# Loads, folds, evictions and matmul order moved inside a four-layer attention and expert kernel

## The chip, the cores and the metric

One core of a Trainium2 chip runs the whole program. The metric is device time in microseconds (us) of one execution. Engines are named as the profile names them: PE is TensorE (matrix products), PEld its weight loads, DVE is VectorE, ACT is ScalarE, POOL is GpSimd, SP is SyncE, which issues most DMAs here.

## What is computed

Four layers act on x [2, 1024, 256] float32, 2048 tokens in all. Cut to what this change touches:

```python
# layers 0 and 2: attention, 16 heads of 64, one shared key and value head
xn = layernorm(x, g)
q, k, v = xn @ Wq, (xn @ Wkv)[..., :64], (xn @ Wkv)[..., 64:]
# layer 2 only: q, k = l2norm(q) * q_scale, l2norm(k) * k_scale
# layer 2 only: the bias of a head depends on i - j, by a small network over 1024 positions
h = silu(ln(pos @ w0 + b0, g0))
h = silu(ln(h @ w1 + b1, g1))
bias = (h @ w2 + b2)[i - j + n - 1]
out = softmax(causal(q @ k.T + bias)) @ v @ Wo

# layers 1 and 3: 8 experts, top 2 of a softmax, and a shared expert for all tokens
y = sum over 2 of w * ((leaky(x @ w_gate[e]) * (x @ w_up[e])) @ w_down[e])
y = y + (leaky(x @ sw_gate) * (x @ sw_up)) @ sw_down

# second half of each layer: top 1 of 16 experts with capacity; top 2 of 8 experts (layer 1);
hmid = gelu(x @ w1[e].T + b1[e])          # layer 1, F = 512
y = hmid @ w2[e].T + b2[e]
# product keys (layer 2); top 1 of 8 experts (layer 3)
```

## The kernel before

Tokens are 16 tiles of 128 (`NT`). The program is a straight row of phases; each is a `with Phase` block with its own semaphores and tiles, and ends in a barrier of all engines. Within a phase each engine has its own instruction stream. `pipeline(eng, n, unroll, (lag, fn), ...)` writes it: in iteration i it calls each `fn` in the order listed, for tile i - lag; `unrolled` writes the same order without a loop. Engines meet through `Steps`, named counts on a semaphore: `wait_ge(s.sem, s.after("xT", t))` waits until step "xT" of tile t is done.

The phases that matter here, with the names that the change touches:

- `setup` (L161) loads x on SP and waits for it (L170, L171), while POOL makes constants. `null_phase` then loads the mask and the null key and value (L505 to L508) and prepares the mask, for layer 0 and again for layer 2.
- `qkv_phase` (layers 0 and 2). SP loads weights; ACT and DVE fold the layer norm's gain into them (`wf`, L312, and `wnull`, L354 to L374) before anything else. Then per tile: `moments` and `normalised` on DVE, two transposes on PE (`ps_x`), their copy by ACT (`xnT`, L323), products of 1168 columns in three PSUM banks b0, b1 (512 columns each) and b2 (144). ACT evicts b0 (L329), DVE b1 and b2 (`results`, L408). In layer 2 (`normal`) q and k are normalised: ACT squares (`sq`, L335), DVE reduces (`norms`, L413), ACT takes the root (`nr`, L340), POOL scales q (`qn`, L476), PE transposes it (`ps_t`, L300), ACT copies it out (`qo`, L344). In layer 2 x itself is first gathered: POOL fetches two rows a token (L1002), DVE adds them (`combine`, L1011).
- `route_phase` is the router, once for each expert layer. Per tile: `turned` (PE transposes, L1193), `xT_out` (ACT), `logits` (PE and DVE), per group of four tiles `choose`, `ranks`, `slots` (DVE and PE), after which POOL scatters rows to their slots (L1165). With a shared expert (first halves of layers 1 and 3) `gate_up`, `down`, `hidden`, `hundredth` and `y_out` follow `AHEAD` = 10 tiles behind the logits, and all 16 turned tiles are kept (`RING`). `finish` (DVE) computes slot positions once all tiles are done. SP also loads the weights of the next phase's experts (`experts.load`, L1830).
- The second router of layer 1 also holds `BiasTable`, the small network for layer 2's bias. Its stages are spread over the router's tiles by `bias_table(t, u)` on PE, ACT and DVE: first layer t = 1 to 4, `second_product` (PE, L2126) at t = 5, then `second_layer` (DVE, L2094), `root`, `normalise`, `silu`, `turn`, `turned_half`, `last_product`, `last_bias` at t = 6 to 11. SP stores the table of 16 x 1152 (L2046).
- `kept_experts_phase` (layer 1's second experts, 39 slot tiles). SP loads 128 rows a tile (`load`, L1875, a ring of four), POOL copies the tile's expert weights (`ws`, L1902), PE turns the rows (L1915), multiplies by w1 (`hidden`, `ps_h`, L1924), ACT applies GELU (`hT`, L1947), PE multiplies by w2 (`outputs`, `ps_y`, L1933), DVE adds the bias (L1969), SP stores (L1879). PE's order in an iteration is transposes(t), outputs(t - 2), hidden(t - 1). In the same phase one POOL DMA (L1890) writes the bias table out once for each partition, 8 MB in `bias_by_partition`.
- `core_phase` of layer 2 reads that copy. `product_key_phase`: SP loads `wq` and eight blocks of keys into a tile that POOL clears first (`zeroed`); PE waits for all of it before its first transposes.

Of the kernel before, what the change touches and what calls it, by code (L numbers as in the profile page):

```python
# [29 lines left out]
P = 128  # L30
# [130 lines left out]
def setup(nc, pool, c, x_in):  # L161

    with Phase(nc, pool) as ph:
        loaded, zeroed = ph.sem(), ph.sem()
        made = ph.sem()
        block = ph.stack.enter_context(nc.Block())

        @block.sync
        def _(sp):
            sp.dma_start(c["x"][:], x_in.rearrange("b (t p) d -> p (b t) d", p=P)).then_inc(loaded, 16)  # L170
            sp.wait_ge(loaded, 16)  # L171
# [15 lines left out]
def qkv_phase(nc, pool, c, att, g, wq, wkv, null_bias, q_scale=None, k_scale=None, clear=None, gather=None, yg=None):  # L187
# [9 lines left out]
    with Phase(nc, pool) as ph:  # L197
# [38 lines left out]
        act_r = ph.steps("b0 v")  # L236
        dve_r = ph.steps("b1 b2")
# [27 lines left out]
        def _(pe):  # L265
# [3 lines left out]
            pe.wait_ge(folded, 2 * KD)  # L269

# [7 lines left out]
            def products(t, u):  # L278
                pe.wait_ge(act_x.sem, act_x.after("xnT", t))
                for m, (lo, hi) in enumerate(banks):  # L280

                    if m == 0:
                        pe.wait_ge(act_r.sem, act_r.after("b0", t - 1))
                    else:
                        pe.wait_ge(dve_r.sem, dve_r.after(f"b{m}", t - 1))
# [21 lines left out]
        def _(act):  # L307
            for s in (act_0, act_x, act_r, act_s, act_n, act_t):
                s.open(act)
            act.wait_ge(weights, 16 * len(loads))  # L310
            for k in range(KD):
                act.activation(wf[:, k, 0:NULL], w[:, k, :], ACT.Copy, scale=gcol[:, k:k + 1]).then_inc(folded, 1)  # L312

            def root(t, u):
                act.wait_ge(dve_0.sem, dve_0.after("moments", t))

                act.wait_ge(dve_1.sem, dve_1.after("rstd", t - 4))
                act.activation(sd[:, u, :], mv[:, u, 1:2], ACT.Sqrt, bias=c["eps"][:, 0:1]).then_inc(act_0.sem, 1)

# [5 lines left out]
            def results(t, u):  # L325
# [3 lines left out]
                act.activation(raw[:, u, 0:BANK], ps_q[:, 0:BANK], ACT.Copy).then_inc(act_r.sem, 1)  # L329
                act.wait_ge(dve_r.sem, dve_r.after("b2", t))  # L330
                act.activation(att["v"][:, bass.ds(t, 1), :], raw[:, u, V:V + DH].unsqueeze(1), ACT.Copy).then_inc(act_r.sem, 1)
                if normal:
                    act.wait_ge(act_r.sem, act_r.after("b0", t))
# [17 lines left out]
        def _(dve):  # L351
            for s in (dve_0, dve_1, dve_r, dve_n, dve_k, dve_t):
                s.open(dve)
            dve.wait_ge(weights, 16 * len(loads))  # L354

            if normal:
                dve.tensor_scalar(ktab[:, 1, :], ktab[:, 0, :], 8.0, None, ALU.mult).then_inc(tabled, 1)
                dve.wait_ge(tabled, 1)
                dve.tensor_tensor(ktab[:, 0, :], ktab[:, 1, :], ktab[:, 3, :], ALU.mult).then_inc(tabled, 1)
            else:  # L360
                dve.memset(ktab[:, 0, :], DH ** -0.5).then_inc(tabled, 1)
                dve.memset(ktab[:, 1, :], DH ** -0.5).then_inc(tabled, 1)
            dve.wait_ge(tabled, 2)
            dve.tensor_tensor(ktab[:, 2, :], ktab[:, 1, :], att["nk"][:], ALU.mult).then_inc(tabled, 1)
            dve.wait_ge(tabled, 3)
            for k in range(KD):
                dve.tensor_tensor(wnk[:, k].rearrange("p (h n) -> p h n", n=DH),
                                  w[:, k, 0:INNER].rearrange("p (h n) -> p h n", n=DH),
                                  ktab[:, 2, :].unsqueeze(1).to_broadcast([P, H, DH]), ALU.mult).then_inc(tabled, 1)
            dve.wait_ge(tabled, 3 + KD)  # L370
            dve.tensor_reduce(wnull[:], wnk[:].rearrange("p k (h n) -> p k h n", n=DH), AX, ALU.add).then_inc(tabled, 1)
            dve.wait_ge(tabled, 4 + KD)
            for k in range(KD):
# [115 lines left out]
def null_phase(nc, pool, c, att, null_kv, mask, k_scale=None):  # L489


    with Phase(nc, pool) as ph:
# [11 lines left out]
        def _(sp):  # L504
# [3 lines left out]
            if normal:  # L508
                sp.dma_start(ks[:], row(k_scale, DH)).then_inc(loaded, 16)
# [2152 lines left out]
```

## Time and profile before

| | us |
|---|---|
| median of 3 runs (lowest, highest) | 3140.67 (3137.79, 3150.18) |
| the profiled execution, and its span | 3143.92, 3142.2 |
| PE busy, DVE busy, ACT busy, POOL busy | 2531.5, 1590.1, 1317.3, 939.2 |

Phases that the change touches, from the first to the last instruction in the timeline (us from the start of the span):

| phase | from | to | long |
|---|---|---|---|
| setup, null of layer 0 | 0.84 | 17.27 | 16.4 |
| projections, layer 0 | 18.20 | 144.62 | 126.4 |
| router with shared expert, layer 1 | 926.92 | 1040.39 | 113.5 |
| (expert phase of layer 1's first half) | 1041.41 | 1114.56 | 73.2 |
| second router and bias table, layer 1 | 1115.52 | 1226.22 | 110.7 |
| kept experts, layer 1 | 1233.14 | 1444.43 | 211.3 |
| projections, layer 2 | 1454.85 | 1615.27 | 160.4 |
| product keys | 2222.06 | 2641.73 | 419.7 |
| router with shared expert, layer 3 | 2642.52 | 2748.80 | 106.3 |

A row of the timeline gives start, duration, engine, source line, operation with the tile written and the tiles read, and in brackets the idle time ahead of it with what ended that. Busy shares of the whole span say little here, since phases have different limits; each edit is read in its own phase. The time between the end of a phase and the start of the next is the barrier and whatever ended without a row.

### The profile page before, as it was taken

How to read it: one execution, taken by the hardware profiler on the slowest of the kernel's cores; microseconds unless marked ns; L12 is line 12 of the kernel's file. 1: busy time of each engine (PE TensorE's matmuls, PEld its weight loads, DVE VectorE, ACT ScalarE, POOL GpSimd, SP SyncE). 2: the span in 40 equal slices, each digit the busy share in tenths (PEclk: the TensorE clock that was granted, in tenths of full speed). 3: DMA queues.
4: the chain of work that ended last, by engine and by line, in shares of the span. 5: the costliest groups of instructions: out<-in, count | busy, mean ns of one | idle time of the engine just before them, and what ended most of it. 6: DMA issues, size and time to landing. Idle time of an engine off the chain costs nothing. (4 is left out here: it accounts for less than half of the span.)

```text
span 3142.2 us, 56143 instructions
## 1 busy us (share of the span) xinstructions
PE 2531.5 (81%) x16442; PEld 2062.9 (66%) x16472; DVE 1590.1 (51%) x4387; ACT 1317.3 (42%) x3132; POOL 939.2 (30%) x1173
## 2 busy tenths in 40 slices
PE   4799999987877944784779999998599997783696
PEld 2477777767776833673447777777477776772685
DVE  3366666545115354113866666664478885425111
ACT  2365666743221421222445666674244442152221
POOL 0132333312014445342433333321233331344002
PEclk9999999997897966997989999999799998895898
DMA  7022121202663364211111222210200001144585
GB/s 260 30 69 81 62 90 61 89 17 116 232 202 95 103 214 145 82 52 53 32 58 67 75 77 75 77 61 15 77 1 1 0 0 56 49 137 177 191 308 186
DMA packets 150616, 296.57 MB, mean 94 GB/s; under 512 B 24918, under 2 KB 110166, under 8 KB 144320
## 3 DMA queue, kind: packets, MB, share of 16 engines
q1 hardware_dynamic: 136112, 254.53, 23.7%
q0 software_dynamic: 14352, 40.22, 4.2%
q8 instruction: 71, 1.16, 0.2%
q14 instruction: 81, 0.66, 0.1%
HBM read 240.25 MB, written 64.56 MB: 97 GB/s over the span
## 5 line engine op out<-in xcount | busy, mean ns | idle before, releaser
L787 DVE CUSTOM_DVE_ANT_0 prob_l<-ps_l,bias_l,nsn 128x1024 f32<-128x1024 f32 (+3 forms) x256 | 276.8, 1081 | 113.5 <-DVEq L786 66.5
L787 DVE CUSTOM_DVE_ANT_0 cur_sb<-ps_h,bias_s,nsn 128x128 f32<-128x128 f32 (+3 forms) x256 | 139.8, 546 | 241.4 <-DVEq L786 240.9
L862 ACT ACTIVATE prob_l<-prob_l,nmax 128x1024 f32<-128x1024 f32 (+3 forms) x256 | 252.1, 985 | 2.4 <-DVE nmax L787 2.0
L718 PE MATMUL ps_l<-khi,stage 128*128 128x512 f32 (+3 forms) x512 | 241.3, 471 | 10.3 <-POOL stage L691 10.3
L682 POOL COPY nsn<-nsn 128x4 f32 (+1 forms) x128 | 23.9, 187 | 715.5 <-DVE diff L804 572.3
L724 PE MATMUL ps_pt<-ident_sb,prob_l 128*128 128x128 f32 x1664 | 231.3, 276 | 5.3 <-ACT cur_sb L846 2.3
L846 ACT ACTIVATE cur_sb<-ps_pt 128x128 f32<-128x128 f32 (+3 forms) x256 | 110.9, 433 | 268.3 <-PE ps_pt L724 268.2
L691 POOL TENSOR_TENSOR stage<-qo,stage 64x256 fp32r<-64x256 f32 x256 | 200.6, 783 | 46.5 <-POOLq L690 46.5
L724 PEld LDWEIGHTS ps_pt<-ident_sb,prob_l 128*128 128x128 f32 x1664 | 186.4, 141 | 29.6 <-ACT cur_sb L846 13.8
L287 PE MATMUL ps_q<-wf,xnT 128*128 128x512 f32 (+1 forms) x384 | 150.8, 547 | 52.2 <-ACT xnT L323 52.2
L2248 POOL TENSOR_TENSOR ss<-simx,sim 128x4096 f32<-128x4096 f32 x16 | 113.3, 7084 | 240.9 <-DVE simx L2396 240.9
L1648 ACT ACTIVATE hT<-ps_h,mlp_ws 128x128 f32<-128x128 f32 x312 | 88.9, 368 | 223.0 <-PE ps_h L1621 223.0
L718 PE MATMUL ps_l<-klo,stage 128*128 128x512 f32 (+3 forms) x512 | 181.2, 354 | 0.0
L1002 POOL DMA_INDIRECT yg<-slot_outputs,slot x96 | 99.7, 1039 | 226.9 <-PEq L88 198.3
L287 PEld LDWEIGHTS ps_q<-wf,xnT 128*128 128x128 f32 x384 | 72.0, 206 | 132.1 <-issue 118.3
L712 PE MATMUL ps_l<-km,ident 128*128 128x384 bf16 (+5 forms) x482 | 152.8, 317 | 0.0
L1621 PEld LDWEIGHTS ps_h<-xT,mlp_ws 128*128 128x128 f32 x1248 | 147.9, 195 | 2.7 <-DVE xT L1663 0.8
L1621 PE MATMUL ps_h<-xT,mlp_ws 128*128 128x128 f32 x1248 | 148.4, 278 | 0.0
L1632 PE MATMUL ps_y<-mlp_ws,hT 128*128 128x256 f32 x624 | 143.1, 383 | 0.7 <-ACT hT L1648 0.7
L862 ACT ACTIVATE cur_sb<-cur_sb,nmax 128x128 f32<-128x128 f32 (+3 forms) x256 | 142.6, 557 | 0.0
L1632 PEld LDWEIGHTS ps_y<-mlp_ws,hT 128*128 128x128 f32 x624 | 116.7, 192 | 15.6 <-issue 0.9
L724 PE MATMUL ps_pt<-ident_sb,cur_sb 128*128 128x128 f32 x640 | 116.7, 280 | 6.0 <-ACT acc L846 3.0
(342 smaller groups left out, 6298.7 us busy)
## 6 DMA issues: line engine op xcount, KB each, us to landing
mlp_ws<-in_L_ffn_experts_dram SPq DMA_DIRECT2D x39, 2052.0 KB, 7.5
xs<-slot_rows SPq DMA_DIRECT2D x156, 128.0 KB, 2.1
slot_outputs<-ys SPq DMA_DIRECT2D x156, 128.0 KB, 1.9
slot_rows<-zero_sb SPq DMA_DIRECT2D x1, 16384.0 KB, 51.5
bias_l<-in_fside_16xSxS_dram SPq DMA_DIRECT2D x16, 512.0 KB, 3.5
mlp_w<-in_L_ffn_experts_dram SPq DMA_DIRECT2D x8, 1024.0 KB
bias_by_partition<-bias_table POOLq DMA_DIRECT2D x1, 8192.0 KB, 38.1
bias_l<-bias_by_partition SPq DMA_DIRECT2D x16, 512.0 KB, 3.3
```

Of the source, the lines that this page charges most:

```text
L287: ins = pe.matmul(ps_q[:, lo:hi], xnT[:, u % 2, k, :], wf[:, k, lo:hi], start=(k == 0), stop=(k == KD - 1))
L691: gp.tensor_tensor(stage[other, x.b, s, hp], q_t, stage[own, x.b, s, hp].bitcast(F32), ALU.subtract).then_inc(gp_s[s].sem, 1)
L712: pe.matmul(out[:, 0:hi - lo - diagonal], c["ident16"][:], att["km"][:, b, lo:hi - diagonal], start=True, stop=False, skip_group_check=True)
L718: ins = pe.matmul(out, stage[:, b, s, x.h % 2, x.h // 2, :], att[part][:, b * S + lo:b * S + hi], start=False, stop=part == "klo", skip_gr ...
L724: ins = pe.transpose(ps_pt[:, bank, (k - first) * P:(k - first + 1) * P], prob[x.s][:, x.h, k * P:(k + 1) * P], c["ident"][:])
L787: dve.tensor_tensor_reduce(out=spans(x, prob), in0=scored(x), in1=spans(x, bias), scale=-1.0, scalar=nsn[:, b, s, h:h + 1], op0=ALU.add, o ...
L846: act.activation(pT[x.s][:, 0:n, place(x.h)], ps_pt[:, 0, 0:n * P].rearrange("p (k n) -> p k n", n=P), ACT.Copy).then_inc(act_t[x.s].sem, 1)
L862: act.activation(prob[x.s][:, x.h, 0:x.W], prob[x.s][:, x.h, 0:x.W], ACT.Exp, bias=nmax[:, x.b, x.s, x.h:x.h + 1], scale=-1.0, accum_out=r ...
L1002: gp.indirect_dma_start(out=yg[k][:, t, :], out_offset=None, in_=self.ys_dram[0:self.n_slots, :], in_offset=bass.IndirectOffsetOnAxis(ap=s ...
L1621: ins = pe.matmul(o, ws[:, u, k * F + f * P:k * F + (f + 1) * P], xT[:, u % 2, k * P:(k + 1) * P], start=(k == 0), stop=(k == KD - 1))
L1632: ins = pe.matmul(ps_y[:, u % 2, 0:D], hT[:, u % 2, f * P:(f + 1) * P], ws[:, u, w2 + f * D:w2 + (f + 1) * D], start=(f == 0), stop=(f == ...
L2248: gp.tensor_tensor(ss[:, u % 2].rearrange("p h (a b) -> p h a b", b=NK), simx[:].unsqueeze(3).to_broadcast([P, HR, NA, NK]), sim[:, 1].uns ...
```

## The change

- Setup no longer loads x. The null phase of layer 0 issues that load last of its loads, with a semaphore of its own, and DVE waits for it ahead of the first moments in `qkv_phase`.
- In `qkv_phase` PE waits for the folded weights only ahead of the first products, and DVE and ACT fold after the moments and the root of tiles 0 and 1.
- In layer 2 ACT evicts bank b1 as well as b0; DVE keeps b2.
- The 8 MB copy of the bias table is 16 DMAs of 0.5 MB on SP, one behind each row load of tiles 4 to 19.
- `AHEAD` is 6 and `RING` 8 in routers with a shared expert.
- In layer 1's second router SP issues the expert load e only once the logits of tile e are done, and the second half of the bias table stands after the tile loop on PE, ACT and DVE.
- In the kept experts PE's order is transposes(t), hidden(t - 1), outputs(t - 2).
- In the product keys the load of `wq` goes ahead of the wait for the cleared tile, and PE waits for the keys ahead of its first queries.

The diff, cut to its core:

```diff
@@ setup / null_phase @@
-            sp.dma_start(c["x"][:], x_in.rearrange("b (t p) d -> p (b t) d", p=P)).then_inc(loaded, 16)
-            sp.wait_ge(loaded, 16)
...
+            if x_load is not None:
+                x_in, x_arrived = x_load
+                sp.dma_start(c["x"][:], x_in.rearrange("b (t p) d -> p (b t) d", p=P)).then_inc(x_arrived, 16)
             sp.wait_ge(loaded, n_loads)
@@ qkv_phase @@
-        act_r = ph.steps("b0 v")
-        dve_r = ph.steps("b1 b2")
+        act_r = ph.steps("b0 b1 v" if normal else "b0 v")
+        dve_r = ph.steps("b2" if normal else "b1 b2")
...
-            pe.wait_ge(folded, 2 * KD)
...
             def products(t, u):
+                if isinstance(t, int) and t == 0:
+                    pe.wait_ge(folded, 2 * KD)
                 pe.wait_ge(act_x.sem, act_x.after("xnT", t))
...
                 act.activation(raw[:, u, 0:BANK], ps_q[:, 0:BANK], ACT.Copy).then_inc(act_r.sem, 1)
+                if normal:
+                    act.wait_ge(pe_q.sem, pe_q.after("b1", t))
+                    act.activation(raw[:, u, BANK:2 * BANK], ps_q[:, BANK:2 * BANK], ACT.Copy).then_inc(act_r.sem, 1)
...
+                if isinstance(t, int) and t == 1:
+                    act.wait_ge(weights, 16 * len(loads))
...
+            def folded_weights(t, u):
+                if not isinstance(t, int) or t != 1:
+                    return
+                dve.wait_ge(weights, 16 * len(loads))
...
-                for m in (1, 2):
+                for m in ((2,) if normal else (1, 2)):
...
-            stages = [(0, combine), (0, moments), (1, normalised)]
+            stages = [(0, combine), (0, moments), (1, normalised), (0, folded_weights)]
@@ route_phase @@
-    AHEAD = 10 if shared is not None else 0
-    RING = NT if shared is not None else 2
+    AHEAD = 6 if shared is not None else 0
+    RING = 8 if shared is not None else 2
...
+            if experts is not None and table:
+                for e, (dst, src_) in enumerate(experts.loads):
+                    sp.wait_ge(dve_l.sem, dve_l.after("logits", min(e, NT - 1)))
+                    sp.dma_start(dst, src_).then_inc(experts.sem, 16)
...
-                if t == 8:
-                    table.turn(pe, 2)
-                if t == 10:
-                    table.last_product(pe)
...
+            if table:
+                table.turn(pe, 2)
+                table.last_product(pe)
...
-                if t == 6:
-                    table.second_layer(dve)
-                if t == 7:
-                    table.normalise(dve, 2)
-                if t == 9:
-                    table.turned_half(dve, 2)
...
+            if table:
+                table.second_layer(dve)
+                table.normalise(dve, 2)
+                table.turned_half(dve, 2)
@@ kept_experts_phase @@
+            def spread(i):
+
+                first = i * (P // 16)
+                sp.dma_start(spread_dram[:, first:first + P // 16], bass.AP(table_dram.tensor, table_dram.offset + P - 1 - first,
+                                                                            [[S + P, H], [-1, P // 16], [1, S]])).then_inc(spread_done, 16)
...
+                if t >= 4 and t < 4 + 16:
+                    spread(t - 4)
...
-            gp.dma_start(spread_dram, bass.AP(table_dram.tensor, table_dram.offset + P - 1,
-                                              [[S + P, H], [-1, P], [1, S]])).then_inc(spread_done, 16)
...
-            pipeline(pe, n_tiles, 4, (0, transposes), (2, outputs), (1, hidden))
+            pipeline(pe, n_tiles, 4, (0, transposes), (1, hidden), (2, outputs))
@@ product_key_phase @@
-            sp.wait_ge(zeroed, 1)
-            for dst, src in first:
+            for i, (dst, src) in enumerate(first):
+                if i == 1:
+                    sp.wait_ge(zeroed, 1)
...
-            pe.wait_ge(keys_in, 16 * len(first))
...
+                if isinstance(t, int) and t == 0:
+                    pe.wait_ge(keys_in, 16 * len(first))
```

PE in the kept experts' phase, its first iterations before its loop (`ps_x` turned rows, `ps_h` product with w1, `ps_y` product with w2). Before:

```order
L1915 MATMUL ps_x<-ident_sb,xs 128x128 x4
L1924 MATMUL ps_h<-xT,ws 128x128 x8
L1915 MATMUL ps_x<-ident_sb,xs 128x128 x2
L1933 MATMUL ps_y<-ws,hT 128x256 x4
L1924 MATMUL ps_h<-xT,ws 128x128 x8
L1915 MATMUL ps_x<-ident_sb,xs 128x128 x2
L1933 MATMUL ps_y<-ws,hT 128x256 x4
L1924 MATMUL ps_h<-xT,ws 128x128 x8
```

Of the change:

```order
L1936 MATMUL ps_x<-ident_sb,xs 128x128 x4
L1945 MATMUL ps_h<-xT,ws 128x128 x8
L1936 MATMUL ps_x<-ident_sb,xs 128x128 x2
L1945 MATMUL ps_h<-xT,ws 128x128 x8
L1954 MATMUL ps_y<-ws,hT 128x256 x4
L1936 MATMUL ps_x<-ident_sb,xs 128x128 x2
L1945 MATMUL ps_h<-xT,ws 128x128 x8
L1954 MATMUL ps_y<-ws,hT 128x256 x4
```

The second product of a tile stood ahead of the next tile's first product and now stands behind it.

ACT in layer 2's projection loop, one tile (`raw` evicted products, `v` values, `sq` squares, `qo` turned q, `xnT` turned x). Before:

```order
L329 ACTIVATE raw<-ps_q 128x512
L330 ISA
L331 ISA
L331 ACTIVATE v<-raw 128x64
L333 REGISTER_ALU
L335 ACTIVATE sq<-raw 128x1088
L344 ISA
L344 ACTIVATE qo<-ps_t 128x1024
L322 REGISTER_ALU
L323 ACTIVATE xnT<-ps_x 128x256
```

Of the change:

```order
L327 ACTIVATE raw<-ps_q 128x512
L329 REGISTER_ALU
L330 ACTIVATE raw<-ps_q 128x512
L332 ISA
L332 ACTIVATE v<-raw 128x64
L336 ACTIVATE sq<-raw 128x1088
L345 ISA
L345 ACTIVATE qo<-ps_t 128x1024
L320 REGISTER_ALU
L321 ACTIVATE xnT<-ps_x 128x256
```

A second eviction of 512 columns stands ahead of the values, the squares and the copy of the next tile's turned x.

DVE at the end of layer 1's second router, where its stream goes over to the next phase (`wt` expert weights of tokens, `h` and `hT` of the bias table). Before:

```order
L1463 SCALAR_TENSOR_TENSOR slot<-pos,rk 128x16
L1504 TENSOR_SCALAR z<-z 128x16
L1508 RECIPROCAL wt<-z 128x16
L1509 TENSOR_TENSOR wt<-z,wt 128x16
L88 UNCONDITIONAL_BRANCH
```

Of the change:

```order
L1512 RECIPROCAL wt<-z 128x16
L1513 TENSOR_TENSOR wt<-z,wt 128x16
L2115 TENSOR_TENSOR h<-ps_bias,b_168 128x2048
L2081 BN_STATS stats<-h 128x6 x8
L2084 BN_AGGR mv<-stats 128x2 x8
L2100 RECIPROCAL rstd<-sd 128x8
L2102 TENSOR_SCALAR h<-h,mv,rstd 128x256 x8
L2104 TENSOR_TENSOR h<-h,g_169 128x2048
L2109 COPY hT<-ps_bias 128x1024
L2111 MEMSET h 16x128
```

The second half of the table stood between tiles and now stands behind the weights, the last DVE work of the phase.

## Rows read from the trace of the kernel before

**Rows 1.** Waits in the kept experts' phase, 1233 to 1445: total us, times, longest.
```profile
PE ps_y L1933 <- ACT hT L1947: 41.2, 38, 2.4
```

**Rows 2.** Timeline, kept experts: start, us, engine, line, operation [idle before <- releaser].
```profile
1262.21 0.44 PE L1915 MATMUL ps_x<-ident_sb,xs 128*128 128x128 f32 x2 [3.73 <-DMA xs<-slot_rows]
...
1331.83 1.89 POOL L1902 COPY ws<-mlp_w 128x2048 f32 x1
...
1334.38 1.99 PE L1933 MATMUL ps_y<-ws,hT 128*128 128x256 f32 x8 [1.01 <-ACT hT L1947]
...
1338.38 0.34 SPq L1875 DMA_DIRECT2D xs<-slot_rows  x1
...
1339.46 1.99 PE L1933 MATMUL ps_y<-ws,hT 128*128 128x256 f32 x8 [1.09 <-ACT hT L1947]
```

**Rows 3.** Page, DMA issues: KB each, median us from issue to landing.
```profile
xs<-slot_rows SPq DMA_DIRECT2D x156, 128.0 KB, 2.1
...
bias_by_partition<-bias_table POOLq DMA_DIRECT2D x1, 8192.0 KB, 38.1
```

**Rows 4.** Timeline, start of the program.
```profile
2.09 0.29 POOL L184 CAST ident<-ident_sb 128x128 bf16<-128x128 f32 x1
...
10.13 0.36 SPq L505 DMA_DIRECT2D m<-in_mask_BxS_bk_dram  x1
...
24.42 0.11 DVE L361 MEMSET ktab<- 128x64 f32 x1 [9.19 <-DMA nb_row<-cond_null_attn_bias_dram]
...
29.61 0.37 DVE L374 TENSOR_SCALAR wf<-wnull,gcol 128x16 f32<-128x16 f32 x2
...
33.01 3.78 PE L287 MATMUL ps_q<-wf,xnT 128*128 128x512 f32 x4 [0.47 <-ACT xnT L323]
```

**Rows 5.** Timeline, start of layer 2's projection.
```profile
1468.31 0.48 DVE L1011 SCALAR_TENSOR_TENSOR x_sb<-cur_sb,wt,x_sb 128x256 f32<-128x256 f32 x1
...
1473.51 2.08 PE L287 MATMUL ps_q<-wf,xnT 128*128 128x512 f32 x2 [0.47 <-ACT xnT L323]
```

**Rows 6.** Timeline, layer 2's projection loop.
```profile
1543.92 1.28 DVE L413 TENSOR_REDUCE n<-sq 128x17 f32<-128x1088 f32 x1
...
1545.11 0.89 DVE L408 COPY raw<-ps_q 128x512 f32<-128x512 f32 x2
...
1545.67 0.58 ACT L329 ACTIVATE raw<-ps_q 128x512 f32<-128x512 f32 x1
...
1548.71 4.19 PE L287 MATMUL ps_q<-wf,xnT 128*128 128x512 f32 x12 [2.23 <-ACT xnT L323]
```

**Rows 7.** Windows: us; busy (x) PE, PEld, DVE, ACT, POOL; clock; DMA; GB/s.
```profile
954.70:964.39 9.69, 5.20 (x27) 4.94 (x25) 6.51 (x32) 1.53 (x4) 5.42 (x6) 0.50 0.77 184
2664.06:2671.46 7.40, 4.02 (x20) 3.83 (x20) 3.71 (x21) 1.15 (x3) 4.83 (x5) 0.50 0.20 72
```

**Rows 8.** Timeline, layer 3's router, behind the slot arithmetic.
```profile
2726.26 2.07 PE L1238 MATMUL ps_y<-wd,hT 128*128 128x256 f32 x4 [6.12 <-DVE hT L1474]
```

**Rows 9.** Timeline, layer 1's second router with the bias table.
```profile
1163.14 2.29 DVE L2094 TENSOR_TENSOR h<-ps_bias,b 128x2048 f32<-128x2048 f32 x1 [8.53 <-remote]
...
1169.66 0.16 DVE L1370 COPY logits<-ps_x 128x8 f32<-128x8 f32 x1
...
1191.45 0.17 DVE L1370 COPY logits<-ps_x 128x8 f32<-128x8 f32 x1 [4.44 <-PE ps_x L1201]
...
1191.87 0.33 SPq L2046 DMA_DIRECT2D bias_table<-h  x1
...
1210.33 0.29 DVE L1424 TENSOR_TENSOR ex<-logits,mx 128x128 f32<-128x128 f32 x1
...
1226.04 0.18 DVE L1509 TENSOR_TENSOR wt<-z,wt 128x16 f32<-128x16 f32 x1 [0.45 <-DVE wt L1508]
...
1233.40 0.80 SPq L1875 DMA_DIRECT2D xs<-slot_rows  x2
```

**Rows 10.** Timeline, start of the product keys.
```profile
2229.47 0.69 PE L2264 MATMUL ps_x<-ident_sb,xs 128*128 128x128 f32 x2 [10.65 <-DMA kbd<-in_L_ffn_keys_dram]
```

More of the change, by code:

```diff
@@ L158, in bc, with setup @@
     return ap.unsqueeze(2).to_broadcast(shape)
-def setup(nc, pool, c, x_in):
+def setup(nc, pool, c):
     with Phase(nc, pool) as ph:
-        loaded, zeroed = ph.sem(), ph.sem()
+        zeroed = ph.sem()
         made = ph.sem()
         block = ph.stack.enter_context(nc.Block())
-        @block.sync
-        def _(sp):
-            sp.dma_start(c["x"][:], x_in.rearrange("b (t p) d -> p (b t) d", p=P)).then_inc(loaded, 16)
-            sp.wait_ge(loaded, 16)
         @block.gpsimd
@@ L283, in products @@
                         pe.wait_ge(act_r.sem, act_r.after("b0", t - 1))
+                    elif m == 1 and normal:
+                        pe.wait_ge(act_r.sem, act_r.after("b1", t - 1))
                     else:
@@ L309, in _ @@
                 s.open(act)
-            act.wait_ge(weights, 16 * len(loads))
-            for k in range(KD):
-                act.activation(wf[:, k, 0:NULL], w[:, k, :], ACT.Copy, scale=gcol[:, k:k + 1]).then_inc(folded, 1)
             def root(t, u):
@@ L318, in root @@
                 act.activation(sd[:, u, :], mv[:, u, 1:2], ACT.Sqrt, bias=c["eps"][:, 0:1]).then_inc(act_0.sem, 1)
+                if isinstance(t, int) and t == 1:
+                    act.wait_ge(weights, 16 * len(loads))
+                    for k in range(KD):
+                        act.activation(wf[:, k, 0:NULL], w[:, k, :], ACT.Copy, scale=gcol[:, k:k + 1]).then_inc(folded, 1)
             def transposed_x(t, u):
@@ L332, in results @@
                 if normal:
-                    act.wait_ge(act_r.sem, act_r.after("b0", t))
+                    act.wait_ge(act_r.sem, act_r.after("b1", t))
                     act.wait_ge(dve_n.sem, dve_n.after("sumsq", t - 2))
@@ L385, in moments @@
             def moments(t, u):
+                if x_arrived is not None and isinstance(t, int) and t == 0:
+                    dve.wait_ge(x_arrived, 16)
                 if gather:
@@ L1314, in _ @@
                 act.activation(z[:, 1, :], z[:, 1, :], ACT.Exp).then_inc(exped, 1)
+            if table:
+                table.root(act, 2)
+                table.silu(act, 2)
+                table.turned_first(act, 2)
+                table.last_bias(act)
         @block.vector
@@ L2533, in build @@
         spread_dram = nc.dram_tensor("bias_by_partition", (H, P, S), F32, kind="Internal").ap()
-        setup(nc, pool, c, a["x"])
+        x_arrived = nc.alloc_semaphore("x_arrived")
+        setup(nc, pool, c)
         def given_bias(h, qt):
```

69 lines of the change are left out of this document (33 added, 36 removed).

## The prediction

> **What bounds the kernel now.** The program is a row of phases with a barrier between any two, so an edit is worth what it takes out of its own phase. The chain of waits is of no use here (it holds only the last 28 us), so I read, stretch by stretch, the table of waits, the timeline by engine and the busy time by windows. In the phase of the kept experts the waits name one thing: TensorE's second product waits for ScalarE's GELU, 41.2 us in 38 waits [rows 1]. In one iteration the reader is to see this gap, 1.01 and 1.09 us ahead of two second products that follow each other [rows 2]. In layer 2's projection loop VectorE runs with no gap: its reduction ends at 1545.20 and its copies out of PSUM start at 1545.11 [rows 6]. In the router phases with a shared expert TensorE has gaps early, at half clock (4.02 us busy of 7.40, granted clock 0.50), and works off the shared expert in a tail later [rows 7]. In layer 1's second router the scatter of rows ends last, beside weights on VectorE [rows 9].
>
> **The sum, against the profiled run's own 3143.92 us** (3.25 above the median of the three runs).
>
> *Kept experts, -43.* TensorE's order in an iteration becomes transposes(t), first product(t-1), second product(t-2): the first product now stands between a tile's first product and its second, and covers the GELU. From one second product to the next it is 1339.46 - 1334.38 = 5.08 us, 1.09 of it waiting [rows 2]; 3.99 remain. 38 waits by 1.08 (41.2/38) are the 41.2 us [rows 1]; I take 39, since one tile in the pipeline's fill still waits and small gaps stay. Besides, TensorE waited 3.73 us once for rows, while the 8 MB copy ran for 38.1 us [rows 2, 3]. The copy becomes 16 pieces of 38.1/16 = 2.4 us, one per iteration, 16 x 3.99 = 64 us in all, so that wait goes: -3.7. What could be late next: GpSimd's weight copy needs 1.89 us a tile [rows 2], half an iteration. SP's row loads: a load goes out 1338.38 - 1336.37 = 2.0 us after the second product before it, and lands 2.1 us later [rows 2, 3]; in the new order two iterations (8.0 us) lie between that product's end and the transposes that use the rows, so 3.9 us are to spare, and a piece takes 2.4. All these hide. Bounds: -46 (all of both waits and a little clock) and -28 (16 iterations each 1 us longer behind the copies).
>
> *Start, -9.* The first work of setup ended at 2.38, but the next phase's first load left at 10.13, because setup waited for x [rows 4]. From 2.38 with a barrier of some 0.9 us (my estimate, from the gaps between phases in the table of phases) the null phase starts near 3.3: -6.8. The x load, now last in that phase's loads, takes as long as before, so it still runs when the weights of the projection are issued; I give back 0.8, up to 1.7. VectorE folded the weights from 24.42 to 29.98, only then took the moments of tile 0, and products began at 33.01, 8.59 after the weights [rows 4]. Now moments, normalisation and transposes of tile 0 stand ahead of the fold, x being there sooner than the weights, and the products wait for the fold alone: 5.6 and a hop. -3. Bounds of both: -10 and -7.
>
> *Same reordering in layer 2, -2.* VectorE takes up tile 0 at 1468.31, when its fold is done, and products start at 1473.51 [rows 5]: 5.2 us of combine, moments, normalisation, transposes. Two combines and moments now come first and push the fold back by about 3.0, since tile 1's gathered rows land only about when the weights do: 5.2 - 3.0 = 2.2. Bounds 0 and -5.
>
> *ScalarE takes the second bank in layer 2, 0.* VectorE's two copies take 0.89 us [rows 6], the 512-column one some 0.6 of it, so its period falls from 7.6 to 7.0 us. But ScalarE's chain from the end of the reduction (1545.20) to the next products (1548.71) has no gap, and a second eviction like the one of 0.58 us stands in it: 3.51 becomes 4.0. With products of 4.19 us [rows 6], the loop of two tiles is 4.0 + 4.19 + 0.15 to the copy and 7.0 back to the reduction, 15.3 us, or 7.67 a tile against 7.62 now. What VectorE gives, ScalarE takes. In tiles with slower products it may save 0.1. Bounds over 16 tiles: +5 and -6.
>
> *Shared expert four tiles earlier, -7 for both layers.* Work is the same; only gaps that it fills count. The two window rows are the four iterations that stand just ahead of its first product now: 9.69 us in layer 1, where rows come by gather, and 7.40 in layer 3, with TensorE busy 5.20 and 4.02 of them [rows 7]. The gaps to fill are 4.5 and 3.4 us. The new work there runs at half clock as the old does, and VectorE's choice of experts stops it once more: -4.5 and -2.5. VectorE's 10 us block of slot arithmetic still stops TensorE, 6.12 us [rows 8]. Bounds: -8 each, if the whole earlier start counts, and +2 each.
>
> *Layer 1's second router, -1.* VectorE stood still 8.53 us before the bias table's second layer at 1163.14, and took up the next tile's logits only at 1169.66 [rows 9]; without that layer they follow TensorE's product at about 1160.8, 8.9 earlier. Later it stands still 4.44 us behind the table's last product [rows 9], and normalising costs it about 6 (what the second layer's passes took). Slots and positions, now 1210.33 to 1226.22, so come 19.4 earlier and end at 1206.8. But then the table's second half runs with nothing beside it: from 1163.14 to its store at 1191.87 and about 2 more to land, less some 3.6 of tile work in between, is a chain of 27.1 us. 1206.8 + 27.1 + 0.9 = 1234.8 against 1233.40 now: +1.4. Loading experts one per tile, so that gathers have the DMA engines more to themselves, I take at -2.4 for the first tiles. Bounds: -9 (gathers no longer late at all) and +9 (the 7 us between the scatter and the next phase are the barrier's, and come on top).
>
> *Product keys, -1.3.* TensorE's transposes waited 10.65 us for the keys [rows 10]; they and their copy (1.16 us to the queries) now go ahead.
>
> Sum: -43 - 9 - 2 + 0 - 7 - 1 - 1.3 = -63.3, so 3080.6 on the profiled run's scale and, less 3.25, **3077** on the median's.
>
> **The rivals.** *The early starts pay in full.* Shared experts at -8 each and the router at -9 add 17 us of gain: 3060. For it: the tails are TensorE work from end to end. Against: VectorE's blocks stay where they are. *Row loads late behind copy pieces.* 16 iterations 1 us longer: 3077 + 16 = 3093. For it: rows took long to arrive while the copy ran [rows 3]. *The wait only moves.* First product waits for its rows' transposed copy instead, at the same price: 38 x 1.03 back, 3116, so that the change of order does nothing. Against: that copy follows transposes a whole iteration earlier. *Slower than before.* In the kept experts pieces and row loads go through one queue. If a piece held up the row load behind it, an iteration would be as long as a piece. The gain of 63 us is lost once 16 iterations take 3.99 + 63/16 = 7.9 us, and the loss counts from 8.9 us; at 12 us a piece the time is 3077 + 16 x 8 = 3205. Against: a sixteenth of the copy is 2.4 us at its measured rate [rows 3]. The Trainium skill's page "DMA: Bandwidth & Descriptors", section "Queues, rings and completion order", speaks for this rival: descriptors of one queue are consumed in ring order on each DMA engine, while an engine goes round between different queues. By that rule a row load on SP's queue now stands behind the whole piece, where today it shares with a copy on GpSimd's queue; no run of the kernel before shows it.
>
> **How the numbers follow.** Forecast 0.68, full early starts 0.12 (3060), late row loads 0.13 (3093), moved wait 0.03 (3116), slower 0.02; 0.02 for tails that lengthen together (near 3125 to 3150). Measurements of this kernel tell about 0.5%, 16 us, from no change. Faster by more than that, under 3125: 0.95 (all cases but the last two, less 0.01 for what I mis-sized); within 3125 to 3156: 0.03; slower: 0.02. The bounds add up to 3047 at one end (everything at its best) and 3122 at the other; leaving out one tenth at either end, 3048 to 3108.
>
> **What would show it.** Right: in the kept experts the wait for the GELU is gone, iterations take about 4.0 us and the phase some 168; first loads leave near 3.3; layer 2's projection keeps its length of 160 within 6 us while its reorder saves 2; the router phases with shared experts are 2 to 5 us shorter; the bias table's store comes last in layer 1's second router. Wrong: iterations over 4.5 us in the first twenty tiles, TensorE then waiting for rows; a projection loop under 7.3 us a tile; router phases shorter by 8 or more, or longer.

## The result, and the profile after

The changed kernel takes 3075.79 us, the median of 10 runs (3065.14 to 3080.21), against 3142.36 (10 runs, 3136.11 to 3160.1) for the kernel before beside it: a ratio of 0.9778 [0.976, 0.9797], 66.6 us less. The profiled execution takes 3070.1 us with a span of 3068.4, which is 5.7 under its median; that of before is 1.6 over its own. The two profiles therefore differ by 73.8 us in span, some 7 us more than the medians do. By stretches that follow one another without a gap (a phase runs from its first to its last instruction):

| stretch | before | after | difference |
|---|---|---|---|
| start to the end of layer 0's projections | 144.62 | 135.91 | -8.7 |
| on to layer 1's first router | 782.30 | 780.90 | -1.4 |
| layer 1, router with shared expert and its experts | 188.6 | 183.8 | -4.8 |
| second router, to the first instruction of the kept experts | 117.6 | 118.0 | +0.4 |
| kept experts (first to last instruction) | 211.3 | 154.0 | -57.3 |
| on through layer 2's projections | 170.8 | 169.7 | -1.1 |
| layer 2's core | 606.8 | 608.2 | +1.4 |
| product keys | 419.7 | 418.3 | -1.4 |
| layer 3, router with shared expert | 107.1 | 105.1 | -2.0 |
| rest | 393.4 | 394.5 | +1.1 |

In the kept experts, the timeline of the kernel after for TensorE (PE), ScalarE (ACT) and the row load on SP; L1936 transposes, L1945 is the first product, L1954 the second:

```profile
1301.28 0.38 PE L1936 MATMUL ps_x<-ident_sb,xs 128*128 128x128 f32 x2
...
1301.50 1.95 PE L1945 MATMUL ps_h<-xT,ws 128*128 128x128 f32 x16
...
1303.15 0.34 SPq L1886 DMA_DIRECT2D xs<-slot_rows  x1
...
1303.29 1.89 PE L1954 MATMUL ps_y<-ws,hT 128*128 128x256 f32 x8
1303.49 1.14 ACT L1968 ACTIVATE hT<-ps_h,b1s 128x128 f32<-128x128 f32 x4 [2.60 <-PE ps_h L1945]
...
1305.02 0.38 PE L1936 MATMUL ps_x<-ident_sb,xs 128*128 128x128 f32 x2
```

One iteration is 1305.02 - 1301.28 = 3.74 us, where it was 5.08 [rows 2]. No PE row has an idle time in brackets. ScalarE's GELU runs beside the second product of the tile before (1303.29 to 1305.18) and is done at 1304.63, 2.39 us before its own tile's second product at 1307.02. The table of waits of this phase (total us, times, longest) shows the same from the other side: the row that stood there [rows 1] is gone, and the only wait of PE itself is the first, for the first rows.

```profile
DVE ys L1990 <- PE ps_y L1954: 113.6, 39, 3.7
ACT hT L1968 <- PE ps_h L1945: 96.2, 38, 2.8
...
PE ps_x L1936 <- DMA xs<-slot_rows: 6.5, 1, 6.5
```

Now the others wait for PE. The windows of the kernel after (busy us and count of PE, PEld, DVE, ACT, POOL, then granted clock, DMA share, GB/s) say that PE is full, first with the copy running and then without:

```profile
1260.00:1280.00 20.00, 20.00 (x143) 18.65 (x142) 4.52 (x12) 5.70 (x20) 10.70 (x12) 1.00 0.64 210
...
1300.00:1320.00 20.00, 20.00 (x138) 18.52 (x137) 3.88 (x10) 6.60 (x24) 10.15 (x11) 1.00 0.23 72
```

The same kind of row for the kernel before, in the steady part of its loop:

```profile
1300.00:1320.00 20.00, 15.88 (x105) 14.13 (x104) 3.40 (x8) 4.56 (x16) 8.06 (x8) 1.00 0.16 53
```

The DMA issues of that phase in the kernel after (KB each, median us from issue to landing), and SP's timeline at one piece of the copy with the row loads ahead of it and behind it:

```profile
bias_by_partition<-bias_table SPq DMA_DIRECT2D x16, 512.0 KB, 4.2
xs<-slot_rows SPq DMA_DIRECT2D x39, 128.0 KB, 2.1
```

```profile
1231.38 0.43 SPq L1886 DMA_DIRECT2D xs<-slot_rows  x1
1231.86 0.58 SPq L1897 DMA_DIRECT2D bias_by_partition<-bias_table  x1
...
1235.12 0.43 SPq L1886 DMA_DIRECT2D xs<-slot_rows  x1
```

A piece lands 4.2 us after its issue, and the next row load goes out 3.3 us behind it (1231.86 to 1235.12), so that little of the piece is left ahead of that load.

At the start of the program, the timeline of the kernel after answers to [rows 4]:

```profile
3.11 0.41 SPq L511 DMA_DIRECT2D m<-in_mask_BxS_bk_dram  x1
...
4.51 0.43 SPq L518 DMA_DIRECT2D x_sb<-in_x_dram  x1
...
12.78 0.38 SPq L252 DMA_DIRECT2D w<-in_L_cond_Wq_dram  x1
...
15.10 0.43 DVE L394 BATCH_NORM_STATS2 stats<-x_sb 128x6 f32<-128x256 f32 x1 [5.30 <-DMA x_sb<-in_x_dram]
...
19.12 0.11 DVE L365 MEMSET ktab<- 128x64 f32 x1 [2.13 <-DMA nb_row<-cond_null_attn_bias_dram]
...
24.75 6.28 PE L284 MATMUL ps_q<-wf,xnT 128*128 128x512 f32 x12 [7.01 <-DVE wf L378]
```

The first load leaves 7.0 us earlier, and products begin 5.63 us after the weights where it was 8.59. PE's wait ahead of them is now for VectorE's fold (L378) alone.

Layer 2's projection loop in the kernel after, against [rows 6], with two evictions on ScalarE:

```profile
1470.18 1.29 DVE L419 TENSOR_REDUCE n<-sq 128x17 f32<-128x1088 f32 x1
...
1471.57 0.31 DVE L414 COPY raw<-ps_q 128x144 f32<-128x144 f32 x1
...
1471.89 0.58 ACT L327 ACTIVATE raw<-ps_q 128x512 f32<-128x512 f32 x1
...
1472.36 0.59 ACT L330 ACTIVATE raw<-ps_q 128x512 f32<-128x512 f32 x1
...
1475.41 5.88 PE L284 MATMUL ps_q<-wf,xnT 128*128 128x512 f32 x12 [2.78 <-ACT xnT L321]
```

VectorE's copy fell from 0.89 us to 0.31, and the chain on ScalarE, from the end of the reduction (1471.47) to the next products, grew from 3.51 to 3.94. One tile does not tell the loop's pace, since its tiles are of two kinds, by whether the products took 4.19 us or 5.88. From the first tile's reduction to the sixteenth's it is 123.91 us before (1482.86 to 1606.77),

```profile
1482.86 1.28 DVE L413 TENSOR_REDUCE n<-sq 128x17 f32<-128x1088 f32 x1
...
1606.77 1.28 DVE L413 TENSOR_REDUCE n<-sq 128x17 f32<-128x1088 f32 x1
```

and 124.38 in the kernel after:

```profile
1409.39 1.28 DVE L419 TENSOR_REDUCE n<-sq 128x17 f32<-128x1088 f32 x1
...
1533.77 1.28 DVE L419 TENSOR_REDUCE n<-sq 128x17 f32<-128x1088 f32 x1
```

The end of layer 1's second router, against [rows 9]: the bias table's second half now comes last, with nothing beside it.

```profile
1192.31 0.17 DVE L1513 TENSOR_TENSOR wt<-z,wt 128x16 f32<-128x16 f32 x1
1192.51 2.29 DVE L2115 TENSOR_TENSOR h<-ps_bias,b 128x2048 f32<-128x2048 f32 x1
...
1205.83 3.67 PE L2139 MATMUL ps_bias<-ident_sb,h 128*128 128x128 f32 x16 [23.96 <-ACT h L2124]
...
1215.59 0.33 SPq L2067 DMA_DIRECT2D bias_table<-h  x1
1218.84 0.33 SPq L1886 DMA_DIRECT2D xs<-slot_rows  x1
```

The weights end 91.9 us after the phase's start instead of 110.7, and the table's tail of 26.4 us, up to the first row load (1192.48 to 1218.84), gives all of it back; 7.2 us lay there before (1226.22 to 1233.40).

### The profile page after: what moved, and what is told of

It is laid out like the page before. It is cut to its first block and busy times, and to the rows that moved or that the text cites. A ratio compares the mean times of both kernels' runs of the same rounds, so it can differ in the third digit from the quotient of the medians.

```text
span 3068.4 us, 55997 instructions
## 1 busy us (share of the span) xinstructions
PE 2509.8 (82%) x16442; PEld 2051.9 (67%) x16472; DVE 1577.5 (51%) x4371; ACT 1325.0 (43%) x3147; POOL 937.8 (31%) x1172
```

## The experiments

Each run stands against runs of the kernel before on the same chip, and its ratio is to those. Their median is 3127.61 us for the first four runs below, 3145.99 for the four pieces, the doubled GELU, the four edits undone and the fold first, and 3138.14 for the changed kernel again and the three behind it. Times of different groups are compared by ratio or by phase, not as they stand.

### Kept experts: order and copy taken apart

*The order alone*, put into the kernel before:

```diff
-            pipeline(pe, n_tiles, 4, (0, transposes), (2, outputs), (1, hidden))
+            pipeline(pe, n_tiles, 4, (0, transposes), (1, hidden), (2, outputs))
```

> The kernel before with only TensorE's order in the kept experts changed (first product ahead of second product). Theory A (each removed wait of 1.03 us also frees about 0.26 us in which TensorE started again): an iteration 3.73 us instead of 5.04, the phase about 211 - 50 = 161 us, the total 50 us under before, 3092. Theory B (the prediction's price, the wait alone): 38 x 1.03, phase 172, total 3103. Theory C (order is worth little by itself, the copy in pieces is what made the loop short): phase over 190, total over 3120. The single wait for rows during the 8 MB copy (3.73 us before) should remain or grow, since rows are now used up faster while the copy takes the same 38 us.

Measured: 3086.27 us, 0.9857 [0.9837, 0.9876], so 41 us less; the phase took 164.1 us, 47.2 less. Its waits show what is late next, a row load beside the whole 8 MB copy on GpSimd's queue:

```profile
PE ps_x L1915 <- DMA xs<-slot_rows: 7.6, 1, 7.6
```

*The old order in the changed kernel* (the same line turned back):

> The changed kernel with only TensorE's old order in the kept experts. Theory A: iterations of 5.04 us again, the phase about 154 + 38 x 1.31 = 204 us, the total about 50 us above the changed kernel, 3126; no wait for rows. Theory B: 38 x 1.03 = 39 above, 3115. Theory C (pieces did it): phase under 170, total within 10 us of the changed kernel.

Measured: 3117.12, 0.9959 [0.9944, 0.9974]; the phase took 207.3 us, with PE waiting for ScalarE again and not for rows behind the first:

```profile
PE ps_y L1954 <- ACT hT L1968: 42.1, 39, 2.2
...
PE ps_x L1936 <- DMA xs<-slot_rows: 6.4, 1, 6.4
```

So the order is worth 53.3 us in the changed kernel, and the pieces without it 4.0 (211.3 - 207.3), which is the 3.73 of [rows 2].

*The copy as one DMA of 8 MB on SP*, issued behind the row load of tile 4:

```diff
-                if t >= 4 and t < 4 + 16:
-                    spread(t - 4)
+                if t == 4:
+                    spread(0)
```

> The changed kernel with the 8 MB copy as one DMA on SP's queue behind the row load of tile 4, in place of 16 pieces. Theory (descriptors of one queue in order): the row load of tile 5 stands behind the whole copy and lands some 38 us after it, so TensorE waits for rows about 25 to 32 us once, total 3076 + 28 = 3104. Rival (transfers of one queue share the engines like those of two queues): the rows land in about 4 to 5 us as beside GpSimd's copy before, no wait or one of under 4 us, total 3076 to 3080.

Measured: 3088.52, 0.9872 [0.9852, 0.9893]; phase 174.6 us. The timelines of PE and of SP in that kernel:

```profile
1255.74 0.69 PE L1935 MATMUL ps_x<-ident_sb,xs 128*128 128x128 f32 x2 [18.72 <-DMA xs<-slot_rows]
```

```profile
1230.04 7.10 SPq L1890 DMA_DIRECT2D slot_outputs<-ys  x1
1237.19 2.85 SPq L1886 DMA_DIRECT2D xs<-slot_rows  x1
```

The row loads stood behind the copy, which was issued at 1221.02 and landed 34.0 us later, and PE went on 0.7 us behind that. The wait was shorter than the 25 to 32 us expected.

*The copy as one DMA on GpSimd's queue*, as before the change, with all else changed:

```diff
-                if t >= 4 and t < 4 + 16:
-                    spread(t - 4)
...
+            gp.dma_start(spread_dram, bass.AP(table_dram.tensor, table_dram.offset + P - 1,
+                                              [[S + P, H], [-1, P], [1, S]])).then_inc(spread_done, 16)
```

> The changed kernel with the 8 MB copy as one DMA on GpSimd's queue at the start of the kept experts, as before. Theory: rows land later for the 38 us of the copy (4.4 us by the trace of before, one of them late enough for a wait of 3.73 us); with iterations of 3.73 us about 10 tiles fall into it and the waits sum to 4 to 10 us, total 3080 to 3086. Rival (the pieces are worth nothing): the same time as the changed kernel, 3076, with no wait for rows.

Measured: 3069.94, 0.9818 [0.9795, 0.9841] against the changed kernel's 0.9778, with intervals that just touch. The phase took 165.4 us. PE waited once, for rows whose load had gone out at 1225.19, 16.3 us before:

```profile
1225.19 1.04 SPq L1886 DMA_DIRECT2D xs<-slot_rows  x1
```

```profile
1241.50 0.69 PE L1937 MATMUL ps_x<-ident_sb,xs 128*128 128x128 f32 x2 [9.72 <-DMA xs<-slot_rows]
1241.98 3.06 PE L1946 MATMUL ps_h<-xT,ws 128*128 128x128 f32 x16
```

and the windows show the granted clock in the wait, in the one iteration behind it and later:

```profile
1232.00:1241.50 9.50, 0.00 (x1) 0.01 (x1) 0.42 (x1) 0.00 (x0) 2.02 (x2) 0.61 0.98 321
1241.50:1246.60 5.10, 5.10 (x26) 4.85 (x27) 0.42 (x1) 1.15 (x4) 0.00 (x0) 0.73 0.36 144
1246.60:1250.00 3.40, 3.40 (x26) 3.24 (x25) 0.76 (x2) 1.14 (x4) 2.02 (x2) 1.00 0.31 115
```

The iteration behind the wait takes 5.10 us instead of 3.73, since part of it runs below the full clock: from 1234.1 to 1244.2 the granted clock is 0.50, the lower of its two levels (1.2 GHz), and from 1244.4 on 1.00 (2.4 GHz). 9.72 + 1.37 = 11.1 us, of the 11.4 by which this phase is longer than the changed kernel's 154.0. So under the new order the pieces are worth 11 us, not 4.

*Four pieces of 2 MB* at tiles 4, 8, 12 and 16 instead of sixteen of 0.5 MB:

```diff
-                if t >= 4 and t < 4 + 16:
-                    spread(t - 4)
+                if t in (4, 8, 12, 16):
+                    spread(t // 4 - 1)
```

> The changed kernel with the copy in four pieces of 2 MB, behind the row loads of tiles 4, 8, 12 and 16, in place of 16 of 0.5 MB. By the one DMA of 8 MB on the same queue (one wait of 18.7 us, phase 174.6) a piece of 2 MB takes about 8.5 us and holds up the next row load for longer than the 3.9 us that rows have to spare: theory, a wait of some 2 to 5 us for each piece, phase 162 to 174 us, total 8 to 20 above the changed kernel. Rival (a piece of a quarter still fits into what rows have to spare): no waits, phase 154 to 156.

Measured: 3078.68, 0.9774 [0.9748, 0.9799], not to be told from the changed kernel as a whole; but the phase took 160.1 us, 6 more, just short of the range expected. A piece landed 9.6 us after its issue, and PE waited behind three of the four:

```profile
1261.35 0.44 PE L1936 MATMUL ps_x<-ident_sb,xs 128*128 128x128 f32 x2 [1.31 <-DMA xs<-slot_rows]
...
1279.16 0.44 PE L1936 MATMUL ps_x<-ident_sb,xs 128*128 128x128 f32 x2 [2.57 <-DMA xs<-slot_rows]
...
1295.64 0.44 PE L1936 MATMUL ps_x<-ident_sb,xs 128*128 128x128 f32 x2 [1.23 <-DMA xs<-slot_rows]
```

*The GELU done twice*, once into a spare tile that nothing reads:

```diff
+                for f in range(FC):
+                    act.activation(spare[:, u % 2, f * P:(f + 1) * P], ps_h[:, u % 2, f * P:(f + 1) * P], func,
+                                   bias=b1s[:, u, f:f + 1])
```

> The changed kernel with ScalarE's GELU of the kept experts done twice a tile (once more into a spare tile), 1.14 us more a tile on ScalarE. Theory (the first product now covers the GELU, with room): iterations stay 3.73 us, the phase 154 us, the total within 3 us. Rival (the cover is only just enough): iterations grow by up to 1.14 us, the phase to as much as 198 us.

Measured: 3076.03, 0.9774 [0.9749, 0.9799]. In its timeline the GELU that counts starts a microsecond later, ends at 1301.96, and nobody waits for it; the iteration is 3.73 us. The phase took 155.9 us, 1.9 more, all of it at its first and last tiles.

```profile
1299.79 1.14 ACT L1970 ACTIVATE spare<-ps_h,b1s 128x128 f32<-128x128 f32 x4 [1.56 <-PE ps_h L1946]
...
1300.80 1.16 ACT L1973 ACTIVATE hT<-ps_h,b1s 128x128 f32<-128x128 f32 x4
...
1301.32 0.38 PE L1937 MATMUL ps_x<-ident_sb,xs 128*128 128x128 f32 x2
...
1305.05 0.38 PE L1937 MATMUL ps_x<-ident_sb,xs 128*128 128x128 f32 x2
```

### The other parts

*The changed kernel again*, on the chip of the next three:

> The changed kernel itself again, as the base of the runs beside it. All theories: 0.978 of before, within 0.002.

Measured: 3075.39, 0.9797 [0.9768, 0.9826]; kept experts 154.0 us.

*The bias table's second half back between the tiles* (`turn`, `last_product`, `root`, `silu` and the others at t = 6 to 11 as before):

```diff
+                if t == 8:
+                    table.turn(pe, 2)
+                if t == 10:
+                    table.last_product(pe)
...
-            if table:
-                table.turn(pe, 2)
-                table.last_product(pe)
```

> The changed kernel with the second half of the bias table back between the tiles of layer 1's second router, as before. Theory (prediction: what the tile loop gains by its leaving, the serial tail gives back): the time from the router's first row to the first row of the kept experts, 118.0 us in the changed kernel, stays within 4 us, and so does the total. Rival 1 (leaving the loop helped and other things ate it): 5 to 10 us longer. Rival 2 (the serial tail costs more than it frees, and the loads one per tile help by themselves): 5 to 10 us shorter.

Measured: 3073.35, 0.9792 [0.9761, 0.9824]; from the router's first instruction to the kept experts' 117.7 us, against 118.4 in the repeat. No gain from the table's new place shows.

*The shared expert ten tiles behind again*:

```diff
-    AHEAD = 6 if shared is not None else 0
-    RING = 8 if shared is not None else 2
+    AHEAD = 10 if shared is not None else 0
+    RING = NT if shared is not None else 2
```

> The changed kernel with the shared expert ten tiles behind the logits and all sixteen turned tiles kept, as before. Theory: the routers of layers 1 and 3 are 3.3 and 2.0 us longer, as the two profiles differ, total 5 us above the changed kernel (prediction: 7). Rival (the lag is worth nothing and the difference of the two profiles was scatter, since the run with only TensorE's order changed had 107.5 and 103.6 us there with the old lag): total within 2 us of the changed kernel.

Measured: 3079.97, 0.9806 [0.9774, 0.9837]; the two routers took 116.2 and 105.3 us. Over all profiles of this study the layer 1 router took 105.3 to 115.7 us with 6 and 107.5 to 116.2 with 10, the layer 3 router 98.3 to 105.0 and 103.6 to 106.3. The means are 111.2 (ten profiles) and 112.4 (four) in layer 1, 103.3 and 105.1 in layer 3. The phases of like code differ by up to 10 us from profile to profile, more than the edit was to bring.

*VectorE evicts the second bank again*:

```diff
-        act_r = ph.steps("b0 b1 v" if normal else "b0 v")
-        dve_r = ph.steps("b2" if normal else "b1 b2")
+        act_r = ph.steps("b0 v")
+        dve_r = ph.steps("b1 b2")
```

> The changed kernel with VectorE evicting the second bank in layer 2 again. Theory (what VectorE gives, ScalarE's chain takes): the projection of layer 2 stays within 2 us of 159.2, total within 3 us of the changed kernel; from the end of the reduction to the next products it is 3.5 us again in place of 3.94. Rival (VectorE, which had no gap, was the bound): projection 8 to 10 us longer.

Measured: 3070.33, 0.9786 [0.9756, 0.9817], no difference in the total. Layer 2's projections took 157.2 us against 158.8 in the repeat, and from the first reduction to the last it is 122.52 us:

```profile
1428.99 1.28 DVE L414 TENSOR_REDUCE n<-sq 128x17 f32<-128x1088 f32 x1
...
1551.51 1.28 DVE L414 TENSOR_REDUCE n<-sq 128x17 f32<-128x1088 f32 x1
```

The profiles of this study, by who evicts the second bank and where the weights are folded, give for that stretch (us):

| | VectorE | ScalarE |
|---|---|---|
| fold first | 123.9 in two | 127.8 in one |
| fold behind the first moments | 120.8 and 122.5 | 124.1 to 124.8 in eight, 127.8 in one |

So ScalarE's eviction costs some 2 to 4 us there, fold for fold; the totals can't show so little.

*Four edits undone at once* (second bank, table's place, shared expert's lag, and the loads of experts one per tile):

```diff
-                for e, (dst, src_) in enumerate(experts.loads):
-                    sp.wait_ge(dve_l.sem, dve_l.after("logits", min(e, NT - 1)))
-                    sp.dma_start(dst, src_).then_inc(experts.sem, 16)
```

(that piece beside the three above)

> The changed kernel with four of its edits undone together: the shared expert's lag back at 10 tiles, the bias table's second half back between the tiles, expert loads all at once, VectorE evicting the second bank. What is left is the x load, the folds, TensorE's order, the copy in pieces and the product keys. Theory (the four together are worth what the prediction gave them, -7 + 0 - 1): 4 to 9 us above the changed kernel, a ratio to before near 0.980 to 0.982. Rival 1 (they are worth nothing): within 3 us of the changed kernel. Rival 2 (one of them costs what another gains): under it by more than 3.

Measured: 3086.29, 0.9807 [0.9786, 0.9828], 8 to 10 us over the three other kernels on that chip (3076.03 to 3078.68), with intervals that touch. Its second router took 128.5 us to the kept experts, its projections of layer 2 155.5, its routers with shared expert 112.4 and 105.2. But with VectorE evicting alone the second router took 127.8 as well, in an execution of 3088.28 us, 18 over that kernel's median, so one profile can't put that length on the edits.

*The fold first again*, as before the change, with x still loaded in the null phase:

```diff
-            stages = [(0, combine), (0, moments), (1, normalised), (0, folded_weights)]
+            folded_weights()
+            stages = [(0, combine), (0, moments), (1, normalised)]
```

> The changed kernel with the weights folded before the first moments again, in both projections; x is still loaded beside the null phase. Theory: the first products of layer 0 stand 2.5 to 3 us later behind the weights (8.6 us in place of about 5.7), those of layer 2 about 2, total 5 above the changed kernel. Rival (another start is as good, since VectorE's work is the same in sum and the loop behind it is bound by VectorE in layer 2): 3 or less.

Measured: 3076.63, 0.9785 [0.9758, 0.9812], no difference that the total can show. The timeline of its start has the weights at 19.28 and the products 8.62 later, where the changed kernel takes 5.63:

```profile
27.90 2.90 PE L284 MATMUL ps_q<-wf,xnT 128*128 128x512 f32 x3 [0.52 <-issue]
```

Layer 0's projections took 126.7 us against 123.1, layer 2's 164.7 against 159.3. The first is seen at its place. The second is one profile, and the same projection code with the fold behind took 158.8 to 163.9; at its place, the first products of layer 2 begin 18.7 us after the phase's start in the three profiles with the fold first and 17.7 to 17.9 in the eleven others.

## Why the prediction came out as it did

The prediction named the right stretch and the right waits, and the median lies 1.2 us from its number. That is closer than its terms were, and so luck: the largest was 14 us too small, and by the medians the small ones were too large together by some 10.

*Kept experts, -43: measured -57.3.* The mechanism held: no wait for the GELU, which even done twice ends 1.36 us before its product (1301.96 and 1303.32). What covers it is named only in part: besides the first product, the new order also puts the second product of the tile before between a tile's two products, and the GELU is done while that one runs; the first product is room to spare.

The term that was mis-sized is the first, 39 us for the order of TensorE's work, where the changed kernel shows 53.3. The prediction priced a wait at its own length and put the iteration at 3.99 us. The iteration became 3.73: in the one of [rows 2] a wait of 1.09 taken out gave 1.35 us, the wait and 0.26 more. Before, the second product began 1.40 us after the transposes, 1.01 of it waiting, so 0.39 of work and restart; after, the first product follows the transposes by 0.22. The second product, which no longer starts after a stop, takes 1.73 to the next start where it took 1.83; the first takes 1.79 where it took 1.78. With the old order put back, the 35 iterations from the fourth tile's transposes to the last's (1233.90 to 1410.05) took 176.2 us, in the changed kernel (1230.33 to 1361.03) 130.7: 45.5 less, or 1.30 each. The other 7.8 of the 53.3 lie at the two ends of the phase, 3.4 ahead of these iterations and 4.4 behind them.

The Trainium skill's page "TensorE: Matmul & The Clock Gate", section "Step-by-step: what each phase is for", says that a stream of products hides the draining of one behind the next and that an isolated one can't. The 0.26 us points the same way, but no run here shows that it is the drain.

The other term, 3.7 us for the copy, was right for the loop that it was read from (4.0 with the old order). It is not the price of the copy in the new loop: rows used up every 3.73 us wait longer beside the same copy, 9.72 us and an iteration at a lower granted clock, 11 in all. So the two edits help each other: 4.0 for the pieces and then 53.3 for the order, or 47.2 for the order and then 10.1 for the pieces (164.1 to 154.0), are the same 57.3.

*What could be late next.* GpSimd's weights hid. SP's loads hid too, but not as costed: a piece landed after 4.2 us where 2.4 was taken, more than the 3.9 to spare. That sum set the whole piece against the spare time; the load goes out only 3.3 us behind the piece, and no row came late.

*Start, -9: measured -8.7.* By its parts: the first load 7.0 earlier (-6.8 forecast), 1.6 us given back in the null phase (8.74 us long instead of 7.14; 0.8 was taken, up to 1.7 allowed), and 3.0 from the fold. The last is shown by the kernel with the fold first, 2.99 us; the rest of layer 0's projections took another 0.3 less.

*Layer 2: -2 and 0, measured -1.1 with the null phase ahead of it.* The reorder brought the first products 0.94 us earlier in the phase (18.69 to 17.75), where 2 was forecast. The move of the second bank was not the even trade that the prediction made of it. The chain on ScalarE became 3.94, as priced, but the 7.62 us a tile that the sum set against 7.67 is the distance of two reductions in the quicker kind of tile alone; over the loop a tile took 8.26 (123.91/15). With the change the quicker tiles fell to 7.2 to 7.3 us, but the slower ones, where the prediction hoped for 0.1 less, rose from some 9.1 to 9.3 to 9.7 to 10.0. Fold for fold, ScalarE's eviction cost some 2 to 4 us of the loop in these profiles, so the first profile's small gain is the reorder's less this. The phase took 157.2 and 155.5 us in the two profiles that keep the reorder and leave the bank to VectorE, less than in any with the whole change (158.8 to 163.9).

*Shared expert, -7: -5.3 by the two profiles (113.5 to 110.2 and 106.3 to 104.3), not shown.* The table's -4.8 in layer 1 holds 1.5 from the expert phase behind, which the edit leaves alone. Undoing it alone moved the total by 4.6 us inside the intervals, and the phases scatter by more.

*Second router, -1: +0.4.* The weights ended 18.8 us earlier in the phase (19.4 forecast) and the tail took 26.4 (28.0). The 2.4 us for the paced loads of experts were not seen; those loads were not undone alone, so that stays open.

*Product keys, -1.3: -1.4.* PE's first transposes now come 1.1 us into the phase (2151.56), and the wait for the keys stands behind them.

By the medians, the -66.6 less the two steady terms (-57.3 and -8.7) leaves about -1 for all other edits, forecast at -11; by the kernel without four of them it is 8 to 10. The interval of the result is 6 us to either side, so which is nearer is open. What makes the router phases differ from profile to profile is open too.

*The rivals.* The wait did not move: the transposed copy was in time. Row loads did not come late behind pieces of 0.5 MB. The mechanism of the slower rival is real, with the size deciding: none at 0.5 MB, 1.2 to 2.6 us for three of four pieces of 2 MB, 18.7 us at 8 MB. This agrees with the rule of the Trainium skill's page "DMA: Bandwidth & Descriptors", section "Queues, rings and completion order", that descriptors of one queue are taken in ring order. The same section of the Trainium skill's page has an engine go round between queues, by which a load on SP's queue would share with a copy on GpSimd's. What that sharing costs is measured here: a row load's rows were used only 16.3 us after its issue, with a wait of 9.72 us, so a queue of its own did not keep the copy away from the loads.

## What to carry to other kernels

When an engine stops once in every iteration, price the removal by the start-to-start times of its steps and not by the wait alone: here a wait of 1.09 us was worth 1.35. Price two edits of one loop together: a background copy that the slow loop nearly hid (4 us) cost the fast one 11. And cut a background copy so that one piece, landing, takes no longer than the loop can do without its next load; on the loop's own queue that can be better than a whole copy on another. And where a loop's iterations are of two kinds, price it over several of them: one interval of 7.62 us stood for a mean of 8.26.

## What the runs showed of the hardware

- Behind an 8 MB DMA on SP's queue, SP's own issue of the next transfers was slow: 7.10 us for a store and 2.85 for a load, against 0.34 in the loop.
- A row load of 128 KB let TensorE start only 16.3 us after its issue beside an 8 MB copy on another queue (DMA share 0.98, 321 GB/s in that stretch), where the median of such loads is 2.0 to 2.1 us.
- A stop of TensorE for 9.72 us left the granted clock at 0.73 over the next iteration, 1.37 us of extra time; behind the stop of 3.73 us of the kernel before it was 0.68 (1262.2 to 1267.6). Stops of 1 us in every iteration, as before the change, left it at 1.00 (the window of 1300 to 1320).
